# A four-layer graph network: one-hots made by ScalarE from broadcast indices in place of transposes and VectorE compares

### What is the reference?

```python
# layer 0
x = concatenate([h[src], h[dst], e], axis=1)        # 64 + 64 + 1
m = relu(x @ W1 + b1) @ W2 + b2
h_new = segment_sum(m, dst, num_segments=3125)
# layer 1
msg = relu(x[src] + edge_attr @ We + be)
aggr = segment_sum(msg, dst, num_segments=3125)
# layer 2 (3 steps, degree norms, mean over steps) and layer 3 (10 steps)
x = segment_sum(w[:, None] * x[src], dst)
```

### What does the change do?

The destination one-hot in the transposed form is no longer transposed: SyncE broadcasts the destinations (int32, laid out anew on the host) to 2 x 48 partitions, and ScalarE makes relu(1 - 2|dst - base - row|) of them in two instructions in place. The edge feature goes by DMA into two further rows. The source one-hots, made by one VectorE compare before, are made by ScalarE: five Abs with a bias, one per slice, and one Relu, after the gather of the superblock before is over. The start loses the transposes and copies of the edge feature (they move into the branch for unsorted edges) and gains three small VectorE operations.

```diff
@@ SyncE, layer 0
+                        sp.dma_start(OHT[ROWS * half:ROWS * half + ROWS, b, :].bitcast(i32),
+                                     dst_rows[ds(i, 1), half, :].to_broadcast([ROWS, 4 * P])).then_inc(r.row[b], 16)
+                    sp.dma_start(OHT[2 * ROWS:KROW, b, :], ew1_rows[ds(i, 1), :, :].rearrange("o z e -> (o z) e")).then_inc(r.row[b], 16)
...
@@ VectorE
-    def source_one_hot(r, h, b):
-        v.wait_ge(r.code[b], 16 * (h + 1))
-        n = len(TILES[b])
-        d.tensor_tensor(SOH[:, 0:n], codes[:, b, GT - n:GT].unsqueeze(2).to_broadcast([P, n, SLICES, P]),
-                        qtab.unsqueeze(1).unsqueeze(3).to_broadcast([P, n, SLICES, P]), ALU.is_equal).then_inc(r.soh, 1)
...
-                beside = OH[:, b][:, :, SPAN:SPAN + 1] if r is R[0] else G[:, b, :, F:F + 1]
-                d.tensor_copy(beside, ewflat[:, ds(8 * i, 8)].unsqueeze(2)).then_inc(r.oh[b], 1)
+                if r is R[0]:
+                    return
+                d.tensor_copy(G[:, b, :, F:F + 1], ewflat[:, ds(8 * i, 8)].unsqueeze(2)).then_inc(r.oh[b], 1)
...
@@ ScalarE
-            def product_copy(r, h, b):
-                act.wait_ge(r.tr[b], h + 1 + 1)
-                act.wait_ge(r.pre[b], h + 1)
-                a.activation(OHT[:, b, :], psT[0:2 * (SPAN + 1), :], ACT.Copy).then_inc(r.trc[b], 1)
+            def one_hot_rows(r, i, h, b):
+                act.wait_ge(r.row[b], 48 * (h + 1))
+                spot = OHT[0:2 * ROWS, b, :]
+                a.activation(spot, spot.bitcast(i32), ACT.Abs, bias=biasT[:, ds(i, 1)]).then_inc(r.oht[b], 1)
+                act.wait_ge(r.oht[b], 2 * h + 1)
+                a.activation(spot, spot, ACT.Relu, bias=ones[0:2 * ROWS, :], scale=-2.0).then_inc(r.oht[b], 1)
+
+            def source_one_hot(r, i, h, b, before):
+                n = len(TILES[b])
+                act.wait_ge(r.code[b], 16 * (h + 1))
+                if before is not None:
+                    act.wait_ge(r.y, before)
+                for a_ in range(SLICES):
+                    a.activation(SOH[:, 0:n, a_, :], codes[:, b, GT - n:GT, :], ACT.Abs, bias=minusq[:, a_:a_ + 1]).then_inc(r.soh, 1)
+                act.wait_ge(r.soh, (SLICES + 1) * i + SLICES + 1)
+                a.activation(SOH[:, 0:n], SOH[:, 0:n], ACT.Relu, bias=ones, scale=-2.0).then_inc(r.soh, 1)
 
             def superblock(r, i, h, b, k, kh, q, mb, qh, more):
+                hn, bn = following(h, b)
+                if more and r is R[0]:
+                    one_hot_rows(r, i + 1, hn, bn)
                 act.wait_ge(r.add[b], h + 1 + 1)
                 rows_ = G[:, b, :, 0:F]
                 a.activation(rows_, rows_, ACT.Relu).then_inc(r.relu[b], 1)
-                hn, bn = following(h, b)
-                if more and r is R[0]:
-                    product_copy(r, hn, bn)
+                if exists(r, i + 2):
+                    source_one_hot(r, i + 2, h + 1, b, fetched(hn, bn) + len(TILES[bn]))
...
@@ TensorE
-            def transposes(r, h, b):
...
-            def gather(r, i, b):
-
-                pe.wait_ge(r.soh, i + 1 + 1)
+            def gather(r, i, b, before):
+
+                pe.wait_ge(r.soh, (SLICES + 1) * (i + 1) + 1)
+                if before is not None:
+                    pe.wait_ge(r.sel, 2 * before)
...
-                if more and r is R[0]:
-                    pe.wait_ge(r.trc[b], h + 1)
-                    transposes(r, hn, bn)
```

More of the change, by code:

```diff
@@ L64 @@
 TINY = float(np.finfo(np.float32).tiny)
-C_ALL = 7
-V_DST, V_MIN, V_OVER, V_BASE, V_REL, V_CODE, V_WORST = 1, 2, 3, 6, 8, 14, 15
-B_NEXT, B_MIN, B_DST, B_WORST, B_EW, B_HI = 1, 2, 3, 4, 5, 6
+C_ALL = 8
+C_ROW = 2
+ROWS = 48
+KROW = 2 * ROWS + 2
+V_DST, V_MIN, V_OVER, V_BASE, V_REL, V_CODE, V_BIAS, V_WORST = 1, 2, 3, 6, 8, 14, 17, 18
+B_NEXT, B_MIN, B_DST, B_WORST, B_HI, B_EW = 1, 2, 3, 4, 5, 6
 L_HOLDS, L_ROW0, L_LOW, L_ROWS = 3, 4, 19, 21
@@ L92, in build @@
 def build(nc, x, src, dst, eattr, ew, ew1, W1_0, b1_0, W2_0, b2_0, We, be, W1_1, b1_1, W2_1, b2_1,
-          eps_gin, gamma, beta, lw, xt, out):
+          eps_gin, gamma, beta, lw, xt, dst_rows, ew1_rows, out):
     f32, i32, bf16 = mybir.dt.float32, mybir.dt.int32, mybir.dt.bfloat16
@@ L173, in build @@
         hiS = at(o_tab + TABW + GT * (SLICES * P // 2 + 2 * P), GT, NSB)
-        qtab0 = at(o_tab + TABW + GT * (SLICES * P // 2 + 2 * P + NSB), SLICES)
+        minusq = at(o_tab + TABW + GT * (SLICES * P // 2 + 2 * P + NSB), SLICES)
         assert TABW + GT * (SLICES * P // 2 + 2 * P + NSB) + SLICES <= 3760 and NB * P == SLICES * PER
@@ L177, in build @@
         OH = at(o_oh, 2, 8, SPAN + 1)
-        OHT = at(o_oht, 2, 4 * P, parts=2 * (SPAN + 1))
-        QD = at(o_qd, 2, P, parts=2 * (SPAN + 1))
+        OHT = at(o_oht, 2, 4 * P, parts=KROW)
+        QD = at(o_qd, 2, P, parts=KROW)
         EAT = at(o_oht, 2, 256)
@@ L188, in build @@
         lo_row = at(o_lorow, NWIN, parts=1).bitcast(i32)
+        biasT = at(take(NSB), NSB, parts=2 * ROWS)
+        place = at(take(2), 2, parts=2 * ROWS)
         t = [o_wres]
@@ L281, in build @@
         dsel = banks[7][:, 32:32 + PT * WIN].rearrange("p (a b) -> p a b", b=WIN)
-        qtab = banks[7][:, 80:80 + SLICES]
         psY = [x_.rearrange("p (r f) -> p r f", f=F) for x_ in (banks[6][:, 0:SLICES * F], banks[3][:, 0:SLICES * F])]
@@ L381, in layer_signals @@
                 r.qd = two("qd0")
-                r.tr = two("tr0")
-                r.trc = two("trc0")
+                r.row = two("row0")
+                r.oht = two("oht0")
             else:
@@ L483, in _ @@
                 sp.dma_start(idx[:, b, :], rows(src, b)).then_inc(R[0].idx[b], 16)
-            sp.dma_start(ew1N, ew1.rearrange("(p e) -> p e", e=SBE)[0:NSB, :]).then_inc(s.ld_ew1, 16)
             sp.dma_start(ewN, ew.rearrange("(p e) -> p e", e=SBE)).then_inc(s.ld_ew, 16)
@@ L495, in load_code @@
             def load_code(r, i, b):
-                sp.wait_ge(r.soh, i)
+                sp.wait_ge(r.soh, (SLICES + 1) * (i - 1) + 1)
                 sp.dma_start(codes[:, b, :, :].rearrange("p z e -> p (z e)"), d_code[ds(i, 1), :].to_broadcast([P, GT * P])).then_inc(r.code[b], 16)
@@ L509, in superblock @@
                     for half in range(2):
-                        sp.dma_start(QD[(SPAN + 1) * half:(SPAN + 1) * half + SPAN, b, F * half:F * half + F],
-                                     d_q[ds(base, SPAN), :]).then_inc(r.qd[b], 16)
+                        sp.dma_start(OHT[ROWS * half:ROWS * half + ROWS, b, :].bitcast(i32),
+                                     dst_rows[ds(i, 1), half, :].to_broadcast([ROWS, 4 * P])).then_inc(r.row[b], 16)
+                    sp.dma_start(OHT[2 * ROWS:KROW, b, :], ew1_rows[ds(i, 1), :, :].rearrange("o z e -> (o z) e")).then_inc(r.row[b], 16)
+                    for half in range(2):
+                        sp.dma_start(QD[ROWS * half:ROWS * half + ROWS, b, F * half:F * half + F],
+                                     d_q[ds(base, ROWS), :]).then_inc(r.qd[b], 16)
                 else:
@@ L532, in ordered0 @@
                 edge_loop(sp, 0, superblock)
-                sp.wait_ge(R[0].oh[0], 2 * (NSB // 2 + 1))
-                sp.wait_ge(R[0].oh[1], 2 * (NSB // 2))
+                sp.wait_ge(R[0].oh[0], NSB // 2 + 1)
+                sp.wait_ge(R[0].oh[1], NSB // 2)
                 sp.wait_ge(R[0].pre[0], NSB // 2 + 1 + 1)
@@ L548, in general0 @@
                     sp.wait_ge(R[0].idx[b], 16)
+                sp.dma_start(ew1N, ew1.rearrange("(p e) -> p e", e=SBE)[0:NSB, :]).then_inc(s.ld_ew1, 16)
                 store_rec()
@@ L633, in _ @@
             g.iota(iota, pattern=[[1, P]], base=0, channel_multiplier=0, allow_small_or_imprecise_dtypes=True).then_inc(s.consts, 1)
+            g.iota(place[:, 0:1], pattern=[[0, 1]], base=0, channel_multiplier=1, allow_small_or_imprecise_dtypes=True).then_inc(s.consts, 1)
             pool.wait_ge(s.ld_dst, 16)
@@ L638, in _ @@
             g.iota(starts, pattern=[[PAIR, NPAIR], [STEP, PW]], base=0, channel_multiplier=0, allow_small_or_imprecise_dtypes=True).then_inc(s.consts, 1)
-            g.iota(qtab0, pattern=[[P, SLICES]], base=0, channel_multiplier=1, allow_small_or_imprecise_dtypes=True).then_inc(s.consts, 1)
+            g.iota(minusq, pattern=[[-P, SLICES]], base=0, channel_multiplier=-1, allow_small_or_imprecise_dtypes=True).then_inc(s.consts, 1)
             g.memset(accL, 0.0).then_inc(s.consts, 1)
@@ L684, in _ @@
             d = nc.vector
-            start_rings(v, [s.pair_v, [s.pair_step]] + [x for r in R for x in (r.agg, r.add, [r.m_agg, r.soh])])
+            start_rings(v, [s.pair_v, [s.pair_step]] + [x for r in R for x in (r.agg, r.add, [r.m_agg])])
             V_IN = [0]
@@ L736, in _ @@
             assert V_IN[0] == V_CODE
+            v.wait_ge(s.consts, C_ROW)
+            prep(d.tensor_scalar(place[:, 1:2], place[:, 0:1], float(ROWS), float(-ROWS), ALU.is_ge, ALU.mult))
```

(53 more changed lines are left out.)

### Where does the old version spend its time?

The page is one execution under the profiler, slowest core; times in us unless marked ns, Lnnn a source line. Parts: engine busy times, 40 slices in busy tenths (PEclk is TensorE's granted clock), DMA queues, the critical chain, the costliest instruction groups (busy, mean ns, idle before and its releaser), DMA issues.

```text
span 2767.8 us, 60094 instructions
## 1 busy us (share of the span) xinstructions
PE 2622.2 (95%) x18663; PEld 1741.6 (63%) x18663; DVE 1800.7 (65%) x3704; ACT 401.8 (15%) x871; POOL 1161.5 (42%) x1229
## 2 busy tenths in 40 slices
PE   6899999999999599999999997499999989999998
PEld 5688888888888488888888885333333333333333
DVE  4688888888888699999999996585521111111114
ACT  2122222222222111111111111100100000000001
POOL 4466666666666377777777774000000000000000
PEclk9999999999999799999999998699999999999999
DMA  4222222222222333333333332299999989899997
GB/s 108 47 60 60 61 59 62 59 61 60 60 60 57 66 78 78 78 79 91 81 78 77 78 78 50 79 357 362 335 337 349 351 295 347 304 350 318 352 350 268
DMA packets 405566, 448.18 MB, mean 162 GB/s; under 512 B 183647, under 2 KB 222661, under 8 KB 402234
## 3 DMA queue, kind: packets, MB, share of 16 engines
q1 hardware_dynamic: 352778, 377.18, 42.7%
q0 software_dynamic: 38784, 39.79, 7.8%
q10 hardware_dynamic: 13920, 30.00, 3.1%
HBM read 416.44 MB, written 30.36 MB: 161 GB/s over the span
## 4 chain that ended last, share of the span: by engine, by line
PE 92%; DVE 3%; DMA 2%; issue 1%; ACT 1%; SPq 0%; POOL 0%; DVEq 0%; ACTq 0%
PE bank L1464 30%; PE bank L1642 30%; PE bank L1487 11%; PE bank L1476 7%; PE bank L1451 4%; PE bank L1455 3%; PE bank L1615 2%; PE bank L1440 2%; PE bank L1646 1%; DMA arena<-in_edge_weight 1%; DMA arena<-d_w 0%; PE bank L1596 0%; PE bank L1591 0%; PE bank L1602 0%; ACT arena L1380 0%
## 5 line engine op out<-in xcount | busy, mean ns | idle before, releaser
L1642 PE MATMUL bank<-arena 128*64 128x512 f32 (+1 forms) x4368 | 898.1, 547 | 56.0 <-DVE arena L1065 33.3
L1464 PE MATMUL bank<-arena 128*128 128x320 bf16 x6090 | 881.4, 301 | 8.0 <-DVE arena L813 7.9
L1464 PEld LDWEIGHTS bank<-arena 128*128 128x128 bf16 x6090 | 597.7, 98 | 250.5 <-DVE arena L813 10.0
L650 POOL DMA_INDIRECT arena<-d_p,arena x606 | 574.8, 949 | 300.1 <-issue 250.7
L650 POOL DMA_INDIRECT arena<-d_t,arena x606 | 573.2, 946 | 233.1 <-issue 180.4
L1642 PEld LDWEIGHTS bank<-arena 128*64 128x64 f32 x4368 | 316.8, 136 | 547.4 <-issue 489.5
L1110 DVE TENSOR_TENSOR arena<-bank,arena 128x256 f32<-128x256 f32 (+1 forms) x70 | 27.8, 398 | 600.3 <-PE bank L1615 600.2
L1487 PE MATMUL bank<-arena 128*128 128x150 f32 x2352 | 335.4, 291 | 0.0
L1487 PEld LDWEIGHTS bank<-arena 128*128 128x128 f32 x2352 | 319.8, 189 | 5.3
L820 DVE SCALAR_TENSOR_TENSOR bank<-arena,bank 128x320 f32<-128x320 f32 x404 | 222.6, 552 | 137.6 <-PE bank L1464 137.5
L813 DVE TENSOR_TENSOR arena<-arena,bank 128x1280 bf16<-128x1280 f32 x203 | 299.5, 1475 | 0.0
(11 more groups left out here) (199 smaller groups left out, 1561.0 us busy)
## 6 DMA issues: line engine op xcount, KB each, us to landing
arena<-d_w SPq DMA_DIRECT2D x312, 1024.0 KB, 8.8
arena<-d_code SPq DMA_DIRECT2D x203, 128.0 KB
d_w<-arena ACTq DMA_DIRECT2D x24, 1024.0 KB
arena<-in_edge_attr SPq DMA_DIRECT2D x101, 128.0 KB
arena<-d_p,arena POOLq DMA_INDIRECT x606
arena<-d_t,arena POOLq DMA_INDIRECT x606
arena<-d_rec SPq DMA_DIRECT2D x588, 4.0 KB
arena<-in_src SPq DMA_DIRECT2D x202, 4.0 KB
```

The source lines that it names most:

```text
L650: g.indirect_dma_start(G[:, b, j, 0:F], None, table, bass.IndirectOffsetOnAxis(ap=idx[:, b, j:j + 1], axis=0)).then_inc(r.g[b], 16)
L1464: last = t.matmul(psY[g], SOH[:, g, a_, :], X[:, a_, z, :, :], start=a_ == z == 0, stop=a_ == SLICES - 1 and z == PARTS - 1)
L1642: last = t.matmul(banks[t_ % 4][F * (n % 2):F * (n % 2) + F, 0:w_], old[:, n, :], right, start=n < 2, stop=False)
```

### How long did it take before?

| | us |
|---|---|
| median of three runs | 2766.93 |
| the profiled execution | 2769.71 |
| its span in the trace | 2767.8 |
| TensorE matmul busy | 2622.2 (95%) |
| VectorE busy | 1800.7 (65%) |
| GpSimd busy | 1161.5 (42%) |
| ScalarE busy | 401.8 (15%) |
| TensorE's share of the chain that ended last | 92% |

### Faster or slower?

The edit cost 1.5% of the run time.

The changed kernel takes 2808.64 us (median of 8 runs, 2807.7 to 2811.55) against 2766.94 us before: ratio 1.0153, 95% interval 1.0142 to 1.0164. It is 41.7 us slower; 2747 had been forecast.

What follows compares the result with a forecast made beforehand. TensorE was taken to set the pace in the edge loops. Removed transposes -42 us, ScalarE wait in layer 1 +15 and starts +8 gave -19 us: 2747 us predicted, 8 times in 10 between 2718 and 2778.

Steps and rivals of the forecast that it cites:

- The added broadcasts fit: Edge loops: the added broadcasts and ScalarE's other work, some 6 us a superblock in all, fit without lengthening the loops.
- The 15 us for ScalarE between gathers: Layer 1: source one-hots take ScalarE 3.4 us against TensorE's 3.24, a wait of some 0.15 us a superblock over 101.
- The transposes' 42 us: Layer 0: four transposes a superblock leave TensorE's path, 0.43 us each superblock over about 97, -42 us.
- The risk for the slow side: Both edge loops: ScalarE's stretch becomes 4.0 us, +0.5 us in layer 0, +0.75 in layer 1; 2858 us at worst.
- just enough: Layer 0: the window for making source one-hots between gathers is about 3.5 us, enough for ScalarE's 3.4 us stretch.
- VectorE's relief: Edge loops: taking the 1.475 us compare off VectorE buys nothing by itself, as TensorE did not wait for it.
- The 8 us for the starts: Four superblocks without pair work and each layer's first one-hots, made by ScalarE after its casts, cost 8 us more.

### Why was the prediction wrong?

The change is slower because it puts two new waits in front of TensorE. In layer 1 the single buffer of source one-hots is refilled by ScalarE in 3.7 us between two gathers, while TensorE has 3.24 us of other work, and layer 1 grows by 44.9 us. In layer 0 three paths run side by side and the longest sets the pace: TensorE's work takes 7.60 us a superblock, the gather with ScalarE's refill 7.98, and SyncE's queue, with three more DMA issues in it, 8.43, against 8.20 us before the change. So layer 0 grows by 24.5 us where the removed transposes would have shortened it. 28.8 us came back in layers 2 and 3, by luck: TensorE's code had come to lie elsewhere, and with 26 instructions that never run put ahead of it 23.6 of them were lost again. Together with the start and the transition, +1.2 and -2.2, this is 39.6 us.

- **"The added broadcasts fit" was the step that failed in layer 0.** The forecast said that the added broadcasts and ScalarE's other work fit, and gave SyncE's queue no length. DMA issues and register loads are not counted as busy, so SyncE has no share in the page's table of engines. Before the change its queue still waited for VectorE's add, 85.0 us in 67 superblocks, about 1.3 us each; the new issues take 1.42. After it the queue took 8.43 us a superblock without waiting for anyone. With two of the three loads of edge records taken out of that queue, layer 0 fell from 868.9 to 825.5 us, and with a second buffer of source one-hots as well to 784.7, 59.7 us less than before the change.

- **The 15 us for ScalarE between gathers: right mechanism, a third of the size.** The stretch was put at 3.4 us, 1.6 for five Abs, 1.4 for the Relu and 0.4 for hand-overs, against 3.24 us of TensorE's work. It measures 3.7: the Abs take 2.11 us, the Relu 1.36, the hand-overs 0.19. One Abs of 256 elements takes 496 ns, where a plain copy of 256 elements out of PSUM took 390; they start 0.40 us apart, where the forecast's 1.6 us meant 0.3, so the overlap of 0.1 us was read rightly and the single instruction was taken 0.1 us too short. The estimate had no term for the bias operand: in the trace after, a Relu of 512 elements with a bias from SBUF took 0.72 us, one without 0.633. These two differ in their scale and in their partitions (96 and 128) too, so that the bias makes the difference is argued and not tested. The Trainium skill, "ScalarE: Activation LUTs", section "What ACT_TABLE_LOAD costs", states 280 ns + 0.833 ns an element for an ACTIVATE whose bias is a pointer to one value per partition, about 93 ns more than without, and an overlap of about 93 ns back to back: an estimate by it is 493 ns, with which the trace's 496 agrees, as do starts 0.40 us apart with that overlap.

- **Each wait alone was enough to lose the gain.** With only the queue shortened the kernel took 2766.53 us, with only the second buffer 2757.41, and with both 2677.45; before the change it took 2767. All three have the luck of layers 2 and 3 in them; an estimate without those 28.8 us puts the first two at 2795 and 2786, slower than before.

- **The transposes' 42 us: the price was right, a term was missing.** The forecast took them as 0.43 us of TensorE's time in each of about 97 superblocks, and 0.43 us they are. Once neither new wait was in the way, layer 0's superblock fell from 8.20 to 7.60 us: most of the other 0.17 us is that the product after the segment sum no longer waits for ScalarE's copy of the transposes (it starts 0.92 us after the segment sum, not 1.07). The gain exists; it was hidden behind the two waits.

- **The risk for the slow side had the right mechanism.** It had a stretch of 4.0 us on ScalarE and both loops waiting for it, 2858 us, or 2790 if half of it happened (by its own terms half comes to about 2795). In layer 1 that happened. In layer 0, where the forecast found the window "just enough", ScalarE was too slow as well, but SyncE hid it: with VectorE making the source one-hots again layer 0 still took 866.0 us, and with the queue shortened it waited for ScalarE, 825.5 against 784.7 us.

- **VectorE's relief bought nothing, as forecast.** Its busy time fell from 1800.7 to 1514.7 us, yet layer 1 with the source one-hots back on VectorE takes 756.4 us and with two buffers of them on ScalarE 753.6.

- **The 8 us for the starts did not come**: start and transition together are 1 us shorter, and from the first add of layer 0 to the fifth it takes 58.6 us against 58.3.

### What carries over to other kernels?

Taking work off a busy engine pays only if its new place is not in a handshake: before moving the producer of a single buffer, compare its time from the release of the buffer to the refill with the consumer's other work in that stretch, here 3.7 against 3.24 us, or give it a second buffer, which here was worth 46.6 us in layer 1. Add up the issuing queue as one would an engine, every DMA issue and every register load of an address in one turn of the loop (8.43 us on average here), because the busy table does not show it; how long the queue waits in a turn before the change (1.3 us here) is what new issues may cost. And when a stage moves that the change does not touch, cut the span into stages and take it out of the verdict first: here 28.8 us of gain covered part of a 69 us loss in the edge loops.

### What did the runs show of the hardware?

The place of a loop in TensorE's program was worth some 24 to 29 us. Before the change TensorE's loop over layer 3's steps went on fetching instructions while it ran: 24 instruction packets between 2200 and 2600 us, none in the 400 us from 2270 on after the change, and 25 again in the same stretch once 26 transposes that never run stood ahead of it. Where TensorE ran dry, once for 5.26 us, its granted clock fell too; the rows of the stretch with that stall, before, and of the stretch as far from the start of layer 2's products, after:

```profile
2225.00:2265.00 40.00, 32.64 (x187) 13.09 (x185) 4.32 (x12) 2.02 (x4) 0.00 (x0) 0.87 0.72 239
```

```profile
2294.00:2334.00 40.00, 39.88 (x236) 15.80 (x233) 6.02 (x16) 2.62 (x5) 0.00 (x0) 1.00 0.97 338
```

A granted clock of 0.87 in the mean says that part of those 40 us ran at the lower of the clock's two levels, 1.2 instead of 2.4 GHz. Two later stretches of 40 us, from 2385 and from 2505 us, had 0.88 and 0.91. So a stall seems to cost more than its idle time: 19.8 us of idle time went with 28.8 us of span. How much of the other 9 us is the clock no run separates. The instruction packets are 16 KB each (63 of them moved 1.03 MB before the change). The Trainium skill, "Advanced Engine Details and Errata", section "ISA Cache", lists a cache of 32 KB for an engine's instructions, 128 KB on TensorE, with lines of 16 KB and "Only 2 cache lines!". The packets agree with lines of that size, and the fetches that come and go with the place of the code agree with a cache of few lines; how many it has no run here shows.
